# Mixer norms of two neighbouring sequences from one reciprocal-root pass; VectorE writes the normalised rows

**Trace summary.** One profiled execution on the slowest core, in us unless ns is written; L12 is line 12 of the kernel. 1 busy time (PEld: TensorE's weight loads), 2 busy tenths in 40 slices (PEclk: granted clock), 3 DMA queues, 4 the chain that ended last, 5 costly groups with the idle time before them and its releaser, 6 DMA issues.

```text
span 817.6 us, 11023 instructions
## 1 busy us (share of the span) xinstructions
PE 637.2 (78%) x3188; PEld 403.5 (49%) x3188; DVE 477.3 (58%) x1467; ACT 280.4 (34%) x577; POOL 246.6 (30%) x190
## 2 busy tenths in 40 slices
PE   2689989999997297989499999999987567787500
PEld 1346746558586143433147666576565563333200
DVE  5344788787688043334564758878667852333306
ACT  1445164371517142321033254452441524223200
POOL 0102002012011337877032302311210143777720
PEclk9979999999999686677699999999998887779955
DMA  9991100100249928844691004100103593794469
GB/s 309 376 285 33 53 0 32 51 33 0 84 174 313 332 60 222 216 61 55 188 328 37 26 26 134 38 15 33 52 1 110 171 297 114 195 234 63 58 175 366
DMA packets 68077, 109.35 MB, mean 134 GB/s; under 512 B 7336, under 2 KB 46743, under 8 KB 67520
## 3 DMA queue, kind: packets, MB, share of 16 engines
q1 hardware_dynamic: 51104, 88.11, 33.3%
q0 software_dynamic: 11264, 12.31, 10.0%
q10 hardware_dynamic: 5664, 8.39, 2.9%
HBM read 77.35 MB, written 35.65 MB: 138 GB/s over the span
## 4 chain that ended last, share of the span: by engine, by line
PE 37%; DVE 21%; DMA 14%; issue 10%; DVEq 7%; POOL 5%; ACT 4%; POOLq 0%; ACTq 0%; SPq 0%
PE bank L810 10%; PE bank L802 6%; PE bank L991 6%; DMA acc<-arena,dst_ring 6%; DMA acc<-arena 4%; POOL acc L477 3%; PE bank L965 3%; DMA arena<-acc 2%; PE bank L1104 2%; DVE firsts L1274 2%; POOL arena L471 2%; DMA arena<-zrows,src_ring 2%; DVEq L1278 2%; PE bank L954 1%; PE bank L981 1%
## 5 line engine op out<-in xcount | busy, mean ns | idle before, releaser
L1460 DVE SCALAR_TENSOR_TENSOR arena<-arena,bank 64x96 f32<-64x96 f32 x128 | 40.1, 313 | 138.1 <-ACT arena L680 137.1
L810 PE MATMUL bank<-wregion,arena 128*128 128x256 f32 x512 | 115.2, 384 | 2.7 <-DVE arena L1361 2.7
L802 PE MATMUL bank<-arena,wregion 128*128 128x512 f32 x224 | 103.3, 615 | 7.7 <-DVE arena L1180 4.5
L810 PEld LDWEIGHTS bank<-wregion,arena 128*128 128x128 f32 x512 | 97.6, 192 | 19.9 <-DVE arena L1361 3.5
L477 POOL DMA_INDIRECT acc<-arena,dst_ring x64 | 95.4, 1490 | 32.3 <-issue 20.9
L991 PE MATMUL bank<-wregion,arena 128*128 128x512 f32 x192 | 89.5, 612 | 5.4 <-ACT arena L760 2.8
L471 POOL DMA_INDIRECT arena<-zrows,src_ring x64 | 64.4, 1006 | 59.9 <-issue 40.3
L954 PE MATMUL bank<-ident_s,arena 128*128 128x128 f32 x128 | 33.7, 357 | 52.7 <-ACT arena L592 27.5
L802 PEld LDWEIGHTS bank<-arena,wregion 128*128 128x128 f32 x224 | 43.1, 197 | 60.7 <-issue 48.9
L991 PEld LDWEIGHTS bank<-wregion,arena 128*128 128x128 f32 x192 | 35.8, 194 | 47.4 <-issue 38.7
L954 PEld LDWEIGHTS bank<-ident_s,arena 128*128 128x128 f32 x128 | 15.8, 169 | 84.0 <-issue 84.0
(11 more groups left out here) (191 smaller groups left out, 1087.9 us busy)
## 6 DMA issues: line engine op xcount, KB each, us to landing
wgu_ring<-w_gu SPq DMA_DIRECT2D x38, 384.0 KB, 5.0
arena<-w_gu SPq DMA_DIRECT2D x26, 384.0 KB, 8.3
acc<-zero SPq DMA_DIRECT2D x4, 2304.0 KB, 17.0
arena<-acc SPq DMA_DIRECT2D x18, 512.0 KB, 6.8
wdn_ring<-w_down SPq DMA_DIRECT2D x38, 192.0 KB, 6.1
zrows<-zW SPq DMA_DIRECT2D x8, 640.0 KB, 3.7
arena<-w_down SPq DMA_DIRECT2D x26, 192.0 KB, 9.4
acc<-ybuf SPq DMA_DIRECT2D x8, 512.0 KB, 3.0
```

The source lines that it names most:

```text
L802: last = pe.matmul(bank[:, dst + m, :], w[:, kb, at + m * P:at + (m + 1) * P], src[:, kb, :], start=(kb == 0), stop=(kb == KB - 1))
L810: last = pe.matmul(bank[:, dst + s // 2, (s % 2) * D:(s % 2 + 1) * D], lhs(s, kb), w[:, kb, :], start=(kb == 0), stop=(kb == blocks_in - 1))
L1460: last = dve.scalar_tensor_tensor(out=h2[rows, j % 2, :], in0=sg2[rows, j % 2, :], scalar=w, in1=bank[rows, 2 + j % 2, F:2 * F], op0=ALU.m ...
```

**Old kernel.**

| what | before |
|---|---|
| median of three timed runs | 818.28 us (817.24 to 823.02) |
| the profiled execution | 819.39 us, span 817.6 us, mean granted clock 0.882 |
| busy over the span: TensorE, VectorE, ScalarE, GpSimd | 637.2, 477.3, 280.4, 246.6 us |
| 100 to 165 us of the span (most of steps 1 and 2): TensorE, VectorE busy | 59.89, 54.15 of 65.00 us, granted clock 1.00 |
| 165 to 215 us: TensorE, VectorE busy | 47.90, 42.22 of 50.00 us, granted clock 1.00 |
| VectorE idle in step 1 ahead of the product of the first half (L1347), released by TensorE | 2.05 us |
| VectorE idle ahead of the same product in step 2 | none |
| four aggregates of moments (L1160 or L1293) in one go | 0.38 us |

**Reference program.**

```python
x = x + mixer(layernorm(x))

def mixer(x):                      # its x is layernorm(input)
    h = layer_norm(x, ln1_g, ln1_b); hh = time_shift(h)
    k = (h * tm_mk + hh * (1 - tm_mk)) @ Wk.T      # v and r in the same way
    ...
    x = x + sigmoid(r) * wkv(k, v) @ Wo.T
    h = layer_norm(x, ln2_g, ln2_b); hh = time_shift(h)
    kk = (h * cm_mk + hh * (1 - cm_mk)) @ Wkey.T
    kv = silu(kk) @ Wval.T
    sr = sigmoid((h * cm_mr + hh * (1 - cm_mr)) @ Wcr.T)
    return x + sr * kv
x = x + moe(layernorm(x))          # router scores are needed for every row first
```

**Patch.** The moments of the next sequence's input rows get their own buffers (stx and mvx, laid over the unused `sums`). In the looped steps `x_stats(b + 1)` stands ahead of the work on the rows of b-1, `prep_scale` then forms 12 variances instead of 4 and takes one root of all, and VectorE writes xhat itself (`x_normal`) right after it, ahead of the scale of the finished rows. ScalarE's `x_rows` for xhat goes. In step 0 `first_norm` fills the unused four variances with ones and runs the same pass of 12.

```diff
--- before.py
+++ after.py
@@ -171,6 +171,8 @@
         rstd = sb("rstd", [P, 32])
         sums = sb("sums", [P, SUB * HEADS])
         newton = sb("newton", [P, 32])
+        stx = sums[:, 0:SUB * 6].rearrange("p (s f) -> p s f", f=6)
+        mvx = sums[:, SUB * 6:SUB * 8].rearrange("p (s f) -> p s f", f=2)
         sc = sb("sc", [P, SUB, E])
         scb = sb("scb", [P, SUB, E])
         hi1 = sb("hi1", [P, SUB * GROUPS, 4])
@@ -193,8 +195,8 @@
         winv = sb("winv", [P, SUB])
         key = sb("key", [E, CAP + T])
         firsts = sb("firsts", [E, CAP])
-        x_scale = sb("x_scale", [P, 2 * SUB])
-        x_bias = sb("x_bias", [P, 2 * SUB])
+        x_scale = sb("x_scale", [P, SUB])
+        x_bias = sb("x_bias", [P, SUB])
         bias_z = sb("bias_z", [P, SUB])
         spread = sb("spread", [E, P])
         tokf = sb("tokf", [P, PAIRS])
@@ -654,11 +656,6 @@
                     for i, g in enumerate(KEY_BANKS):
                         act.wait_ge(S["kk_done"], b * (HB // 2) + (i + 1))
                         act.activation(kkT[:, 2 * i:2 * i + 2, :], bank[:, g:g + 2, :], ACT.Silu).then_inc(S["kk_ready"], 1)
-                        if i == 1:
-                            if nxt:
-                                act.wait_ge(S["x_known"], b + 2)
-                                act.sem_inc(S["gated"], 1)
-                                x_rows(b + 1, xhat, SUB, "xhat_ready")
                         if i == 2:
                             if nxt:
                                 act.wait_ge(S["cmix_ready"], b * (KB + 1) + (KB + 1))
@@ -1286,15 +1283,22 @@
                 for s in tiles:
                     dve.bn_stats(stz[:, s, :], ybuf[:, s, :])
 
-            def prep_scale(b):
+            def prep_scale(b, x_too=False):
 
                 after()
                 for s in range(SUB):
                     dve.bn_aggr(mvz[:, s, :], stz[:, s, :])
+                if x_too:
+                    for s in range(SUB):
+                        dve.bn_aggr(mvx[:, s, :], stx[:, s, :])
                 after()
                 dve.tensor_scalar(var[:, 0:SUB], mvz[:, :, 1], EPS, None, ALU.add)
-                after()
-                rsqrt(SUB)
+                if x_too:
+                    x_variances()
+                after()
+                rsqrt(3 * SUB if x_too else SUB)
+                if x_too:
+                    x_normal(b + 1)
                 dve.tensor_copy(scale_z[:], rstd[:, 0:SUB])
                 dve.tensor_copy(scale_all[:, bass.ds((b - 1) * SUB, SUB)], rstd[:, 0:SUB])
                 dve.scalar_tensor_tensor(out=bias_z[:], in0=mvz[:, :, 0], scalar=-1.0, in1=rstd[:, 0:SUB],
@@ -1316,28 +1320,39 @@
                 take_choices(p, phase)
                 first_tokens(keep=False)
 
-            def first_norm(b, by_hand):
-
-                def x_tile(s):
-                    return x_all[:, bass.ds(b * SUB + s, 1), :].rearrange("p a d -> p (a d)")
-                after()
-                stats(x_tile)
-                moments()
-                dve.tensor_scalar(var[:, 0:SUB], mv[:, :, 1], EPS, None, ALU.add)
-                dve.tensor_scalar(var[:, SUB:2 * SUB], mv[:, :, 1], 1.0 + EPS, EPS * EPS, ALU.mult, ALU.add)
-                after()
-                rsqrt(2 * SUB)
-                if by_hand:
-                    for s in range(SUB):
-                        last = dve.tensor_scalar(xhat[:, s, :], x_tile(s), mv[:, s, 0:1], rstd[:, SUB + s:SUB + s + 1],
-                                                 ALU.subtract, ALU.mult)
-                    last.then_inc(S["xhat_ready"], 1)
-                dve.tensor_copy(x_scale[:], rstd[:, 0:2 * SUB])
-                dve.scalar_tensor_tensor(out=x_bias[:].rearrange("p (a s) -> p a s", s=SUB),
-                                         in0=mv[:, :, 0][:, None, :].to_broadcast([P, 2, SUB]), scalar=-1.0,
-                                         in1=rstd[:, 0:2 * SUB].rearrange("p (a s) -> p a s", s=SUB),
-                                         op0=ALU.mult, op1=ALU.mult)\
-                   .then_inc(S["x_known"], 1)
+            def x_tile(b, s):
+                return x_all[:, bass.ds(b * SUB + s, 1), :].rearrange("p a d -> p (a d)")
+
+            def x_stats(b):
+                for s in range(SUB):
+                    dve.bn_stats(stx[:, s, :], x_tile(b, s))
+
+            def x_variances():
+                dve.tensor_scalar(var[:, SUB:2 * SUB], mvx[:, :, 1], EPS, None, ALU.add)
+                dve.tensor_scalar(var[:, 2 * SUB:3 * SUB], mvx[:, :, 1], 1.0 + EPS, EPS * EPS, ALU.mult, ALU.add)
+
+            def x_normal(b):
+                for s in range(SUB):
+                    last = dve.tensor_scalar(xhat[:, s, :], x_tile(b, s), mvx[:, s, 0:1], rstd[:, 2 * SUB + s:2 * SUB + s + 1],
+                                             ALU.subtract, ALU.mult)
+                last.then_inc(S["xhat_ready"], 1)
+                dve.tensor_copy(x_scale[:], rstd[:, SUB:2 * SUB])
+                dve.scalar_tensor_tensor(out=x_bias[:], in0=mvx[:, :, 0], scalar=-1.0, in1=rstd[:, SUB:2 * SUB],
+                                         op0=ALU.mult, op1=ALU.mult).then_inc(S["x_known"], 1)
+
+            def first_norm(b):
+
+                after()
+                x_stats(b)
+                after()
+                for s in range(SUB):
+                    dve.bn_aggr(mvx[:, s, :], stx[:, s, :])
+                after()
+                dve.memset(var[:, 0:SUB], 1.0)
+                x_variances()
+                after()
+                rsqrt(3 * SUB)
+                x_normal(b)
                 after()
 
             def mixer(b, now=True, prev=True, nxt=True):
@@ -1360,6 +1375,8 @@
                     dve.wait_ge(S["v_done"], b + 1)
                     dve.tensor_tensor(sr, sr, bank[:, 6:8, :], ALU.mult).then_inc(S["s_ready"], 1)
                 if prev:
+                    if now and nxt:
+                        x_stats(b + 1)
                     dve.wait_ge(S["cr_ready"], b)
                     dve.wait_ge(S["res_ready"], b)
                     dve.wait_ge(S["rows_ready"], b - 1)
@@ -1389,13 +1406,12 @@
                         dve.scalar_tensor_tensor(out=cmix[:, 0, m], in0=dT[:, m], scalar=col[:, 8, m:m + 1],
                                                  in1=hT[:, m, 0:T], op0=ALU.mult, op1=ALU.add).then_inc(S["cmix_ready"], 1)
                     if prev:
-                        prep_scale(b)
+                        prep_scale(b, nxt)
                     shifted_mix(cmix, ((1, 9),), "cmix_ready")
-                if nxt:
-                    if not prev:
-                        dve.wait_ge(S["x_loaded"], 16)
-                        dve.wait_ge(S["consts_loaded"], 16 * N_CONST)
-                    first_norm(b + 1, False)
+                if nxt and not prev:
+                    dve.wait_ge(S["x_loaded"], 16)
+                    dve.wait_ge(S["consts_loaded"], 16 * N_CONST)
+                    first_norm(b + 1)
                 if prev and now:
                     dve.wait_ge(S["sc_ready"], b)
                     route_scores()
@@ -1638,7 +1654,7 @@
             dve.memset(key[:, 0:CAP], 0.0)
             dve.memset(spread[:], 0.0)
             dve.wait_ge(S["x0_loaded"], 16)
-            first_norm(0, True)
+            first_norm(0)
             dve.wait_ge(S["early_loaded"], 16 * N_EARLY)
             dve.tensor_scalar(nfirst[:], col[:, 4, :], -1.0, -FLOOR, ALU.mult, ALU.add).then_inc(S["setup_done"], 1)
             dve.wait_ge(S["hT_ready"], 1)
```

**Forecast.** TensorE was taken as the bound, busy 59.89 of 65 us. Two looped steps lose 2 x 0.5 us, less up to 2 x 0.5, so 0 to 1 us: no change, 818.5 us, range 814 to 822.

**Effect.** Run time stayed within half a per cent, up by 0.39%.

Both kernels were run 20 times. The changed kernel takes 823.47 us (819.69 to 830.92), the kernel before 821.54 us (817.24 to 826.21). The ratio is 1.0039, with a 95% interval of 1.002 to 1.0058. So the change costs 0.2 to 0.4%, some 2 to 3 us. The 818.28 us that were known for the kernel before the change was the median of three runs; over 20 runs of the same kernel it is 3.3 us higher.

A forecast was written before the change was run, and what follows sets the result against it.

The forecast's parts named there:

- the four row writes stand ahead of the scale and bias: VectorE's shared pass in the looped steps: about 2.1 us more work before scale_z and bias_z, moving TensorE's silu from 105.75 to 107.9.
- the 1.6 us wait for the normalised rows: TensorE's 1.59 us wait for xhat in step 1, behind the third key product, was to go.
- a net loss of 0.5 us: Per looped step: transposes start at 111.5 instead of 111.04, losing 0.5 us where 1.6 was to be won.
- VectorE would reach the routing earlier: VectorE in a looped step: about 2.7 us earlier at the routing, with its separate norm pass of 4.8 us removed.
- the 0.52 us wait of TensorE at the head of the next step: TensorE's 0.52 us wait for VectorE at the head of step 2 should go, since VectorE gains about 2.7 us.
- the third key product would still take 3.70 us: TensorE behind the delayed silu at about 107.9: the key product of 3.70 us ends at 111.5.
- the two looped steps would lose between 0 and 1 us: Sum for both steps: 2 x 0.5 lost, less up to 2 x 0.5 at the head of the next step.
- the steps around these have slack: Steps 0, 3 and 4 were to have slack or be unchanged, with the remaining phases untouched.
- The danger that was named: Strongest way to slower: VectorE's longer pass and early step 2 statistics delay TensorE, 4 to 5 us per step, 827 us.

The follow-up runs named there:

- run 20: Not a label but a count: both kernels were run 20 times, the changed kernel at 823.47 us, the kernel before at 821.54 us, ratio 1.0039.

**Why the prediction was wrong.**

The prediction was no change, 818.5 us with a range of 814 to 822. Measured were 823.47 us and a ratio of 1.0039 (1.002 to 1.0058). Point by point:

- That the four row writes stand ahead of the scale and bias of the finished rows (scale_z and bias_z), and so delay ScalarE's sigmoid, its silus and TensorE's third key product: right, and the main finding. The wait of TensorE for the silu went from 0.67 to 2.53 us in each looped step, and the product started 1.86 us later in it; 2.1 us were forecast. With only these writes moved behind the scale the kernel took 818.14 us against 822.26 us of before on the same chip (0.995 by these medians, 0.993 by the ratio over the runs, 0.9896 to 0.9965).
- That the transposes would then start at once behind the product, and the 1.6 us wait for the normalised rows go: right. From the start of the product to that of the transposes it would have been 3.54 us at full clock instead of 5.29, a gain of 1.75 us, so that the loss of 1.86 us and this gain nearly cancel; a net loss of 0.5 us was forecast.
- That VectorE would reach the routing earlier, and that the 0.52 us wait of TensorE at the head of the next step would go with it: right in the outcome, but not for the reason given. VectorE began the routing 2.5 us earlier (106.29 against 108.80), but then waited 4.12 us for GpSimd and began the mixes at 118.08 instead of 118.16; its later product in front of which TensorE had waited began at 136.76 instead of 136.35. TensorE came to both some 2 us later than before, which alone was enough to end a wait of 0.52 us. The size was larger than counted: behind the transposes TensorE won back 1.28 us in step 1 (0.39 up to the projections and 0.89 from there to the next set of transposes) and 0.43 us in step 2. With the clock held by extra matmuls the two steps took 107.22 us against 108.78 of before, so at full clock this order would have been a small gain in them.
- That the third key product would still take 3.70 us behind the longer wait: this is the step that failed. It was to end at about 111.5 us; it took 5.40 us and ended at 113.7, and it took 5.40 us in both looped steps, in both profiles of the changed kernel. TensorE had been idle 2.5 us, and the granted clock fell from 1.00 to 0.50 behind that, that is from 2.4 to 1.2 GHz; it was back at 1.00 when the transposes began. The prediction took the duration of a matmul as fixed, from a row at full clock. With five otherwise useless matmuls in the wait the silu came as late as ever, but the product took 3.70 us and the two steps together 107.22 us instead of 110.64; with three of them it was 107.26 us.
- That the two looped steps would lose between 0 and 1 us: they lost 1.86. The measured sum is: +3.7 us from the later silu; -3.5 us up to the transposes of the rows (two waits of 1.6 us, and their start, which now overlaps the end of the product); -1.7 us behind them; +3.4 us from the clock. Together that is +1.9 us (108.78 to 110.64 us for the two steps). Without the clock it would be -1.5 us.
- That the steps around these have slack: not quite. TensorE was 0.67 us late at the first transposes of step 1, of which 0.37 us are the key products of step 0, with a granted clock of 0.69 instead of 0.82 between 49 and 53 us, and 0.31 us were there by 42 us. In the five other profiles of kernels with a changed step 0 the same transposes came 0.15 to 0.95 us later than in the kernel before, and in the one other profile with the old step 0 they came 0.06 us earlier. So the size varies from run to run, and whether the change in step 0 causes it is not shown. At 227.60 us, behind the step of the fourth sequence, TensorE is 2.55 us behind (225.05 before). At the first transposes of the experts, at 288.88 us against 287.61, only 1.3 us of it are left.
- The danger that was named, that the statistics placed ahead of the previous rows would delay TensorE in step 2, where VectorE has no idle time: it did not come about. They stand there at 137.90 us, and TensorE's next transposes at 149.28 follow without a wait.
- The starting point of the forecast was the median of three runs of the kernel before, 818.28 us. Over 20 runs it was 821.54 us, with single runs from 817.24 to 826.21. The forecast time lies 5.0 us below the measured one, and 3.3 us of that come from here. The upper bound of the range, 822 us, lay only 0.5 us above this median, and in another set the kernel before itself took 822.26 us. So a range drawn about three runs left almost no room for a loss.

The main cause of the measured loss is thus that VectorE writes 1.4 us of rows ahead of a scale for which another engine waits, and that the 2.5 us wait of TensorE that follows costs it the full clock for most of the next product. The runs show this for the two steps to a tenth of a microsecond: the same instructions with the scale first take 104.48 us there instead of 110.64 us. Of these 6.2 us the clock makes up 3.4, since extra matmuls in the wait alone bring 110.64 down to 107.22 us, and the later silu the other 2.7. The shared root pass is not the cause. With it kept and the rows written by ScalarE, the kernel took 817.67 us against 822.26 us of before on the same chip (ratio 0.9947, 0.9913 to 0.9981).

For the whole kernel the evidence is weaker. The medians follow the two steps roughly. For the changed kernel, with the scale first, with five and with three extra matmuls, with ScalarE writing the rows, and for the kernel before with a delayed scale, the two steps differed from those of before by +1.9, -4.3, -1.6, -1.5, -4.1 and +3.2 us, and the medians from that of the kernel before beside them by +1.9 (+1.2 in the repeat), -4.1, -0.8, -0.8, -4.6 and +1.4 us. What stays open is how the 2.5 us at the end of the mixer turn into the time of the whole kernel. The first 20 runs gave a ratio of 1.0039 and a further 12 runs one of 1.0013 (0.9986 to 1.004), with the same lengths of the two steps. From the first transposes of the experts to the end of the span the eight profiled executions took between 528.2 and 536.6 us, and the longest of these belongs to the kernel with the scale first, one of the two fastest. So single profiles do not show what the change does there, and these phases were not taken apart.

**What to carry to other kernels.**

When several results leave one pass, write first the one for which another engine stands waiting in program order: here the order of two groups of small writes decided between a ratio of 1.001 to 1.004 (two sets of runs) and one of 0.993. When a change moves the wait of TensorE, the time behind it is not that of the old row: price the next matmuls once at full clock and once at half, and look whether a wait behind them would hide the difference. And a saving on an engine that then waits for another does not bring its next result earlier: VectorE, some 2.5 us ahead, waited 4.12 us for GpSimd's difference and began the mixes at nearly the same time as before. Last, run the kernel before often enough to know its median before a range is drawn about it.

**What the hardware showed.**

TensorE's granted clock fell to half behind idle times of 2.5 us in the looped steps, in all four cases seen. Behind 2.02 us (the kernel before with a delayed scale) it fell once and held once, in one and the same execution, and no run shows what decided. Behind 1.1 to 1.6 us it held each time, in all nine waits of that length in the looped steps of the five kernels that have them. Each of the five falls made the eight matmuls of the product 1.7 us longer (5.40 instead of 3.70 us), nearly as much as the 1.86 us by which the wait had grown in the changed kernel. Where TensorE would have waited 1.5 us behind the product, this cost nothing. The fall shows in the rows only after matmuls have started again: the stretch of the wait itself still has a granted clock of 1.00. Three extra matmuls, 1.46 us of work in a wait of 2.5 us, were enough to hold it, in both looped steps.
